# Two-burst shifted scores in softmax attention, and a rearranged autocorrelation tail, in a two-layer decoder

### What does this kernel compute?

```python
x = x + L0_attn(layernorm(x))                # softmax attention
x = x + L0_xattn(layernorm(x), ctx, ctx)     # softmax attention over ctx
x = x + L0_ffn(layernorm(x))
x = x + L1_attn(layernorm(x))                # linear attention with decay
x = x + L1_xattn(layernorm(x), ctx, ctx)     # autocorrelation
x = x + L1_ffn(layernorm(x))                 # mixture of experts

# softmax attention
attn = softmax(einsum('nqhd,nkhd->nqkh', q, k) * scale, axis=-2)
z = einsum('nqkh,nkhd->nqhd', attn, v) @ Wout
# autocorrelation
corr_mean = irfft(rfft(Q) * conj(rfft(K))).mean(axis=-1)
top_w, top_idx = top_k(corr_mean, top_k); top_w = softmax(top_w)
out = sum_i top_w[i] * roll(V, top_idx[i])
out = out @ Wo.T + bo
```

### What was edited?

In a softmax step the shifted scores go in two bursts: row groups 0 and 1, then the second pair of score matmuls of the next step, then row groups 2 and 3. The spreading of the maxima is split into pairs, the round of projections goes between them, and the copy for the mix goes behind all four exponentials. Seven of the variances move from VectorE to POOL.

In the autocorrelation the POOL product of spectra and the value biases move to VectorE. The last output projection of the linear attention, its sum and its variance go later, behind the first group's bias adds. The kernel spectra are read from PSUM, ScalarE copies only half of one, and VectorE does two of the four groups of the odd half. Three of four output biases enter through a one-row matmul. ScalarE normalises the first three groups for the router, from a shift that POOL works out.

```diff
-        def shifted_scores(s):
+        def shifted_scores(s, pair):
             for j in range(J):
-                for g in range(G):
+                for g in (2 * pair, 2 * pair + 1):
                     mm = pe.matmul(bank_t[g][:, j * T:(j + 1) * T], keys(s, g)[:, j, :], queries(s, g),
                                    start=False, stop=(j == J - 1), skip_group_check=True)
...
         for i in range(V):
+            shifted_scores(i, 0)
             if i >= 2:
                 scores(i + 1, 1)
-            shifted_scores(i)
+            shifted_scores(i, 1)
...
-            maxima(i + 1, (0, 1, 2))
+            maxima(i + 1, (0, 1))
             if i in round_at:
                 fill(round_at[i])
+            maxima(i + 1, (2, 3))
             if i >= 1:
                 mix(i)
-            maxima(i + 1, (3,))
...
-                if g == 2 and i >= 1:
-                    copy_mix(i)
+            if i >= 1:
+                copy_mix(i)
...
-            if var_at(i) is not None:
+            if var_at(i) is not None and not late(var_at(i)):
                 vary(var_at(i))
...
+        def spread_of(vg, seqs):
+            pool.wait_ge(stat, Q * (vg + 1))
+            pool.tensor_tensor(dev, st[:, :, 1], st[:, :, 4], ALU.subtract).then_inc(spread, 1)
+            pool.tensor_tensor(var, st[:, :, 2], st[:, :, 5], ALU.add).then_inc(spread, 1)
...
         for g in range(groups):
-            add_biases(g, g % 2)
-            if g + 2 < groups:
-                dve.wait_ge(transformed, Q * (g + 1))
-                au_prepare(g + 2, g % 2)
-            cross(g, g % 2)
-            head_sums(g, g % 2)
+            par = g % 2
+            if g == 1:
+                dve.wait_ge(au_rstd, 2)
+                dve.wait_ge(transformed, 2 * Q)
+                au_prepare(3, 1)
+            add_biases(g, par)
+            if g == 0:
+                finish(B - 1)
+                dve.wait_ge(stat, B)
+                variance(core, dve, LATE, au_var)
+                dve.wait_ge(transformed, Q)
+                au_prepare(2, 0)
+            cross(g, par)
+            head_sums(g, par)
...
-            pool.tensor_tensor(prod[:, par, 0, :, :], q_sp[:, par, :, :], k_sp5[:, par, :, :], ALU.mult)\
-                .then_inc(paired, 1)
...
+        by_head(dve, y_even, in_bank(0, 0), 0, y_even_done)
+        by_head(dve, y_odd, in_bank(1, 0), 0, y_odd_done)
...
-            variance(core, dve, four_seqs(g), ro_var, g)
-            if g >= 1:
-                then.dve_prepare(dve, g - 1)
+            variance(core, dve, four_seqs(g), ro_var, g, half=-0.5)
         then.dve_prepare(dve, groups - 1)
...
+    def act_prepare(act, seqs):
+        for b in range(seqs.start, seqs.stop):
+            act.activation(n[:, b, 0:D], core.x[:, b, :], ACT.Identity, bias=core.dev[:, b:b + 1],
+                           scale=core.rstd[:, b, :]).then_inc(normed, 1)
```

More of the change, by code:

```diff
@@ L84, in four_seqs, with variance @@
     return slice(Q * g, Q * g + Q)
-def variance(core, dve, seqs, s_var, n=0):
+def variance(core, dve, seqs, s_var, n=0, half=0.5):
     st, mean, dev, var = core.stats[:, seqs, :], core.mean[:, seqs, 0], core.dev[:, seqs], core.var[:, seqs]
@@ L136, in __init__ @@
         self.neg_mean = sb("at_neg_mean", [T, B])
+        self.inv_d = sb("at_inv_d", [T, Q])
         self.shift = sb("at_shift", [T, B])
@@ L313, in sync, with late @@
         sp.wait_ge(x_done, V)
+    def late(vg):
+        return GROUPS <= vg < FF + GROUPS - 1
     def gpsimd(pool):
+        def spread_of(vg, seqs):
+            st, dev, var = core.stats[:, seqs, :], core.dev[:, seqs], core.var[:, seqs]
+            mean, half, count = core.mean[:, seqs, 0], core.neg_half[:, seqs], 8 * (vg - GROUPS)
+            pool.wait_ge(stat, Q * (vg + 1))
+            pool.tensor_tensor(dev, st[:, :, 1], st[:, :, 4], ALU.subtract).then_inc(spread, 1)
+            pool.tensor_tensor(var, st[:, :, 2], st[:, :, 5], ALU.add).then_inc(spread, 1)
+            pool.tensor_tensor(mean, st[:, :, 1], st[:, :, 4], ALU.add).then_inc(spread, 1)
+            pool.wait_ge(spread, count + 2)
+            pool.tensor_tensor(dev, dev, half, ALU.mult).then_inc(spread, 1)
+            pool.tensor_tensor(var, var, m.inv_d[:, :], ALU.mult).then_inc(spread, 1)
+            pool.wait_ge(spread, count + 4)
+            pool.tensor_tensor(dev, dev, dev, ALU.mult).then_inc(spread, 1)
+            pool.tensor_tensor(m.neg_mean[:, seqs], mean, half, ALU.mult).then_inc(spread, 1)
+            pool.wait_ge(spread, count + 7)
+            pool.tensor_tensor(var, var, dev, ALU.add).then_inc(spread, 1)
+            pool.wait_ge(spread, count + 8)
         def inverse(vg):
             seqs = slice(Q * (vg % GROUPS), Q * (vg % GROUPS) + Q)
-            pool.wait_ge(varied, 6 * (vg + 1))
+            if late(vg):
+                spread_of(vg, seqs)
+            else:
+                pool.wait_ge(varied, 6 * (vg + 1 if vg < GROUPS else GROUPS + 1))
             pool.tensor_tensor(core.var[:, seqs], core.var[:, seqs], core.eps[:, seqs], ALU.add).then_inc(rstd, 1)
@@ L382, in gpsimd @@
         pool.memset(core.ones[:, :], 1.0).then_inc(made, 1)
+        pool.memset(m.inv_d[:, :], 1.0 / D).then_inc(made, 1)
         pool.wait_ge(ident_in, 16)
         pool.tensor_copy(core.ident_b[:, :], core.ident[:, :]).then_inc(made, 1)
-        pool.wait_ge(made, 4)
+        pool.wait_ge(made, 5)
         inverse(0)
@@ L537, in vary @@
             mean = core.mean[:, seqs, 0]
+            count = 6 * min(vg, GROUPS)
             dve.wait_ge(stat, Q * (vg + 1))
@@ L541, in vary @@
             dve.tensor_tensor(var, st[:, :, 2], st[:, :, 5], ALU.add).then_inc(varied, 1)
-            dve.wait_ge(varied, 6 * vg + 3)
+            dve.wait_ge(varied, count + 3)
             if vg == 0:
@@ L547, in vary @@
                 .then_inc(varied, 1)
-            dve.wait_ge(varied, 6 * vg + 5)
+            dve.wait_ge(varied, count + 5)
             dve.scalar_tensor_tensor(out=var, in0=var, scalar=1.0 / D, in1=dev, op0=ALU.mult, op1=ALU.add)\
@@ L798, in tensor @@
         pe.wait_ge(copied, Q)
-        pe.wait_ge(made, 4)
+        pe.wait_ge(made, 5)
         maxima(0, range(G))
@@ L1002, in linear_and_correlation @@
     (au_var, au_rstd, au_stat, au_normed, transformed, z_copied, projected, k_biased, q_biased, exchanged, crossed,
-     paired, v_copied5, v_biased, summed, corr_done, corr_copied, top, idx, coded, w_sum, w_exp,
-     kernels, k_turned, k_copied, k_spec, k_spec_copied, biased, y_even_done, y_odd_done, o_done,
-     o_copied, wo_done, au_x_done) = core.sems(
+     v_copied5, v_biased, summed, corr_done, corr_copied, ranked, coded, w_sum, w_exp,
+     kernels, k_turned, k_copied, k_spec, k_spec_copied, biased, y_even_done, y_odd_done, y_late_done, o_done,
+     o_copied, wo_done, au_x_done, moved) = core.sems(
         "au",
         "var rstd stat normed transformed z_copied projected k_biased q_biased exchanged crossed "
-        "paired v_copied v_biased summed corr_done corr_copied top idx coded w_sum w_exp kernels "
-        "k_turned k_copied k_spec k_spec_copied biased y_even_done y_odd_done o_done o_copied "
-        "wo_done x_done")
+        "v_copied v_biased summed corr_done corr_copied ranked coded w_sum w_exp kernels "
+        "k_turned k_copied k_spec k_spec_copied biased y_even_done y_odd_done y_late_done o_done "
+        "o_copied wo_done x_done moved")
     groups = B // Q
@@ L1060, in linear_and_correlation, with by_head @@
     kern_t = sb("au_kern_t", [T, BH])
-    k_sp = sb("au_k_sp", [T, 2, B, NH5])
+    k_sp = sb("au_k_sp", [T, B // 2, NH5])
     y_odd = sb("au_y_odd", [T, B, D])
-    def by_head(eng, dst, r, g, done):
+    def by_head(eng, dst, spectrum, g, done):
         seqs = slice(Q * g, Q * g + Q)
-        k = k_sp[:, r, seqs, :].rearrange("p b h -> p (b h)").unsqueeze(2).to_broadcast([T, Q * NH5, D5])
+        k = spectrum.unsqueeze(2).to_broadcast([T, Q * NH5, D5])
         eng.tensor_tensor(dst[:, seqs, :].rearrange("p i (h d) -> p (i h) d", d=D5),
@@ L1070, in by_head, with in_bank @@
             .then_inc(done, 1)
+    def in_bank(r, g):
+        return core.bank[5 + r][:, Q * g * NH5:Q * (g + 1) * NH5]
+    wo_bank = (core.bank[2], core.bank[3], core.bank[7], core.bank[2])
     def sync(sp):
@@ L1146, in vector, with au_prepare @@
         step(B - 2, left=1)
-        def au_prepare(g, par):
-            for i in range(Q):
+        def au_prepare(g, par, which=slice(0, Q)):
+            for i in range(Q)[which]:
                 normalise(core, dve, n_au[:, par, i, :], Q * g + i).then_inc(au_normed, 1)
@@ L1154, in add_biases @@
             if g >= 2:
-                dve.wait_ge(paired, g - 1)
                 dve.wait_ge(exchanged, 2 * (g - 1))
@@ L1162, in cross @@
         def cross(g, par):
+            dve.wait_ge(q_biased, g + 1)
             dve.wait_ge(k_biased, g + 1)
+            dve.tensor_tensor(prod[:, par, 0, :, :], q_sp[:, par, :, :], k_sp5[:, par, :, :], ALU.mult)\
```

(139 more changed lines are left out.)

10 lines of the change are left out of this document (5 added, 5 removed).

### What does the profiler show before the change?

How to read it: one execution, slowest core, us unless ns; L and a number is a source line. 1 busy time by engine, 2 the same in 40 slices (tenths; PEclk the granted TensorE clock), 3 DMA queues, 4 the chain that set the end, 5 groups by cost and what they waited for, 6 DMA issues and landing times.

```text
span 517.0 us, 14259 instructions
## 1 busy us (share of the span) xinstructions
PE 443.5 (86%) x5904; PEld 358.0 (69%) x5904; DVE 352.3 (68%) x894; ACT 249.1 (48%) x534; POOL 231.2 (45%) x261
## 2 busy tenths in 40 slices
PE   2799999999999899899999999895795864999950
PEld 1467778888777676788888888785685643676630
DVE  5656768777888645477777778797896888653114
ACT  4767666667664633666665666353122000444520
POOL 3636667789990443233011113246641102757630
PEclk9799999999999999999999999997798695799995
DMA  7993051220000030030000000000070200234407
GB/s 201 379 369 111 3 165 46 81 84 3 3 3 3 3 107 1 2 99 1 3 1 1 3 2 2 17 28 0 0 247 1 88 2 8 48 116 132 129 25 243
DMA packets 26807, 35.66 MB, mean 69 GB/s; under 512 B 5292, under 2 KB 18808, under 8 KB 26488
## 3 DMA queue, kind: packets, MB, share of 16 engines
q1 hardware_dynamic: 23720, 30.48, 18.0%
q0 software_dynamic: 1280, 2.71, 2.0%
q10 hardware_dynamic: 1744, 1.58, 0.9%
HBM read 29.17 MB, written 5.58 MB: 67 GB/s over the span
## 4 chain that ended last, share of the span: by engine, by line
PE 67%; DVE 22%; issue 4%; DMA 3%; ACT 2%; POOL 1%; SPq 1%; DVEq 0%; ACTq 0%; POOLq 0%
PE bank L1395 9%; PE bank L704 6%; PE bank L710 5%; PE bank L1971 5%; PE bank L730 5%; PE bank L691 4%; PE bank L1963 3%; PE bank L1439 3%; PE bank L785 3%; PE bank L1426 3%; PE bank L1458 3%; PE bank L1468 3%; PE bank L773 2%; DVE at_nmax L554 2%; PE bank L1447 2%
## 5 line engine op out<-in xcount | busy, mean ns | idle before, releaser
L554 DVE TENSOR_REDUCE at_nmax<-bank 128x4 bf16<-128x512 f32 x128 | 82.2, 684 | 29.3 <-PE bank L691 29.3
L473 ACT ACTIVATE at_p<-bank 128x512 f32<-128x512 f32 x128 | 70.5, 607 | 40.3 <-PE bank L710 40.3
L1253 POOL TENSOR_TENSOR li_yT<-li_yT,li_inv 128x512 f32<-128x512 f32 x16 | 20.3, 1268 | 91.7 <-DVE li_inv L1114 91.7
L1802 POOL DMA_INDIRECT mo_rows<-mo_table,mo_src_row x20 | 23.2, 1158 | 43.0 <-DVE mo_dst_row L2136 38.1
L704 PE MATMUL bank<-ident_b,at_nmax 128*128 128x128 bf16 x512 | 40.5, 223 | 0.6 <-ACT at_p L473 0.4
L704 PEld LDWEIGHTS bank<-ident_b,at_nmax 128*128 128x128 bf16 x512 | 32.0, 99 | 10.0 <-ACT at_p L473 7.8
L730 PE MATMUL bank<-at_p,at_v 128*32 128x128 f32 x1024 | 34.6, 276 | 0.5 <-DVE at_o L562 0.5
L154 PE MATMUL bank<-ident_b 128*128 128x128 bf16 x320 | 30.0, 262 | 3.8 <-DVE au_pick L1217 2.0
L1971 PE MATMUL bank<-mo_w,mo_h 128*128 128x128 f32 (+1 forms) x192 | 32.7, 291 | 0.3
L1971 PEld LDWEIGHTS bank<-mo_w,mo_h 128*128 128x128 f32 (+1 forms) x192 | 22.8, 168 | 11.9 <-issue 6.9
L332 POOL TENSOR_TENSOR at_k_j<-at_kT,at_mask 128x512 f32<-128x512 f32 x16 | 16.6, 1039 | 28.4 <-PE bank L710 25.4
(11 more groups left out here) (281 smaller groups left out, 1186.9 us busy)
## 6 DMA issues: line engine op xcount, KB each, us to landing
fo_w<-in_up_stages SPq DMA_DIRECT2D x9, 512.0 KB, 9.9
fo_w<-in_down_stages SPq DMA_DIRECT2D x9, 512.0 KB, 5.1
at_k_ctx<-in_ctx_heads SPq DMA_DIRECT2D x1, 4096.0 KB, 21.5
mo_w<-in_L_ffn_W SPq DMA_DIRECT2D x16, 256.0 KB, 3.2
mo_planes<-mo_zeros SPq DMA_DIRECT2D x1, 2048.0 KB, 7.6
mo_table<-mo_n SPq DMA_DIRECT2D x1, 1088.0 KB, 4.0
x<-in_x SPq DMA_DIRECT2D x4, 256.0 KB, 3.5
au_ctx<-in_ctx SPq DMA_DIRECT2D x4, 256.0 KB, 3.4
```

The source lines that it names most:

```text
L473: act.activation(m.p[:, s % 2, J * g:J * g + J, :], bank_t[g][:, :].rearrange("p (j t) -> p j t", j=J), ACT.Exp, scale=scale).then_inc(exp ...
L554: dve.tensor_reduce(m.nmax[:, s % 2, J * g:J * g + J], bank_s[g % 2][:, :].rearrange("p (j t) -> p j t", j=J), AX.X, ALU.max, negate=True) ...
L1802: pool.indirect_dma_start(out=rows[:, pair, tile, :], out_offset=None, in_=table, in_offset=bass.IndirectOffsetOnAxis(ap=src_row[:, pair, ...
```

### What were the times without the change?

| | before |
|---|---|
| time, median of 3 runs | 518.6 us |
| the profiled execution's time | 518.93 us |
| its span in the trace | 517.0 us |
| PE busy | 443.5 us (86%) |
| DVE busy | 352.3 us (68%) |
| ACT busy | 249.1 us (48%) |
| POOL busy | 231.2 us (45%) |
| mean granted TensorE clock | 0.937 |

### What was expected?

TensorE was taken to bound the softmax attentions and VectorE to lead the autocorrelation's path to the router. 518.6 + 11 for the attentions - 8 for the tail gave about 522 us, range 508 to 533.

### Faster or slower?

Slower: a run takes 2.3% more time than it did.

| | before | after |
|---|---|---|
| time, median | 519.35 us (4 runs) | 532.66 us (4 runs) |
| ratio to before | | 1.0234 (1.019 to 1.0277) |
| the profiled execution's time | 518.93 us | 532.65 us |
| its span | 517.0 us | 530.9 us |
| PE busy | 443.5 us (86%) | 467.3 us (88%) |

The changed kernel is slower by 2.3%. VectorE and POOL have less to do, TensorE 24 us more. Ratios are of the fast executions and not of the medians shown: in the run with one burst, for example, five of ten executions were slow, and the five fast ones have a median of 515.11 us.

What follows compares the result with a forecast made beforehand.

Steps and rivals of the forecast that it cites:

- the softmax attentions: Softmax attentions: the bursts add 16 us in 32 steps, earlier exponentials and variances win back 5; 11 us slower.
- the tail: First bias add of the autocorrelation to the router, led by VectorE: savings there taken together as 8 us.
- The width of a burst: Shifted scores: two row groups overlap only two matmuls, so two bursts cost 1.7 us against 0.91; net 0.5 us a step.
- The win-back in the attentions: Softmax attentions: earlier exponentials and variances on POOL win back at most TensorE's idle 6.2 us, say 5.
- The tail up to the last sum by head: Autocorrelation: without POOL's product two groups of normalisations save about 1.5 us each; group 0 starts some 2 us earlier.
- From there to the first transform back: Autocorrelation: reading the spectra from PSUM gives little; no saving in us was given for this stretch.
- The tail behind the first transform back: Before the router: three normalisation blocks of 1.03 us leave VectorE for ScalarE, saving 3 us.
- The forecast's way to the faster side: Attentions: bursts overlap their neighbours and add nothing, so the tail alone gives about 509 us; faster by over 2% 0.17.

Runs made afterwards that it cites:

- both costs undone: The changed kernel with the shifted scores in one burst again and the router's normalisation of the first three groups back on VectorE: 510.09 us, ratio 0.9805.

### Why was the prediction right in its direction and where it went wrong?

The forecast was 522 us, with a range of 508 to 533, from two terms: the softmax attentions 11 us slower, the tail 8 us faster. The time was 532.66 us, ratio 1.0234: slower, as forecast, but 0.3 us inside the range, and a slowdown of over 2% had been given 0.25 against 0.58 for within 2%. The main cause of the measured slowdown is the split of the shifted scores into two bursts. Put back into one burst, with the rest of the change kept, the kernel took 517.06 us, and the attentions ended 17.4 us earlier. Done alone in the kernel before, the split gave 534.17 us, 2.7% slower.

The stages of the two traces, up to the router's first operation, add up to the 14.0 us by which it came later:

| us | forecast | measured |
|---|---|---|
| two bursts in the attentions | +16 | +17.4 |
| the rest of the change in the attentions | -5 | -4.0 |
| linear attention's end and autocorrelation, up to the last sum by head | -3 - 2 | -4.9 |
| last sum by head to the first transform back | 0 | 0.0 |
| first transform back to the router | -3 | +5.5 |
| sum | +3 | +14.0 |

**The width of a burst: right.** The forecast read from 0.029 us a record in the old burst, against 0.11 for a full-height matmul, that four row groups run at once. It expected 1.7 us for two bursts of two row groups and 0.5 us a step net; measured were 1.68 and 0.56. With both bursts side by side the sixteen matmuls still took 1.35 us against 0.91, so the score pair between them is at most a small part: 0.12 of the 0.56 us. Each row group also writes a PSUM bank of its own, so no run here tells whether the row groups or the banks set the width. The Trainium skill, TensorEngine Tiling (Array Packing), Theoretical Speedup, gives up to four times for a small dimension of 32 and below. This trace agrees: 0.91 us for sixteen matmuls whose full-height price would be 16 x 0.22 = 3.5 us.

**The win-back in the attentions: right in mechanism, slightly large.** The forecast allowed 5 us of the 6.2 in which TensorE idled. The rest of the attention change won 4.0 us with one burst in place. So the attentions lost 17.4 - 4.0 = 13.4 us, where 16 - 5 = 11 had been forecast.

**The tail up to the last sum by head: the size came.** The forecast took 3 us for VectorE's normalisations without POOL's product beside them, and 2 for starting the first group of the autocorrelation before the last output of the linear attention is summed. From the last attention sum to the last sum by head the changed kernel is 4.9 us shorter. How the two terms share this is not shown, since no run undoes one of them alone. Four normalisations did take 1.11 us, against 3.03 for the same four before. But not all that VectorE saved reached the path: the chain of waits runs through TensorE's transforms and projections without a gap from 350.3 to 355.1 us and from 358.6 to 361.1.

**From there to the first transform back: nothing.** It took 13.6 us in both kernels, and little had been forecast. In the profiled execution of the changed kernel the new one-row bias matmuls stand in the chain there: 3.77 us for four, at a granted clock of 0.50. The last transform began 2.35 us behind the start of the last sum by head, against 1.28 before. In the run with the router's normalisation on VectorE the four took 1.98 us at full clock and held nothing back, and the whole stretch took 11.4 us.

**The tail behind the first transform back: the step that failed.** The forecast gave 3 us for moving three blocks of the router's normalisation from VectorE to ScalarE. Up to the last finishing sum the move won 1.7 us; there three of the four sums wait for TensorE's matmul pairs and come 2.68 us apart. Behind the last finishing sum it lost 7.2 us: the router's first operation came after 16.7 us instead of 9.5. So a gain of 3 us was in truth a loss of 5.5, and the tail as a whole won nothing. With the normalisation back on VectorE and the rest kept, the stretch from the first transform back to the router took 22.7 us instead of 28.2, and the kernel 528.51 us.

**Why: ScalarE's own queue, and the clock behind it.** The forecast counted the three blocks as taken off VectorE's path, and did not ask what ScalarE does next. ScalarE also copies each turned group for the router's logits, and in the new program all twelve normalisations stand ahead of the first copy. TensorE then sits nearly idle (0.37 us busy of 2.59), and afterwards its granted clock falls to 0.50, 1.2 GHz, from 398 to 406 us. With 40 idle matmuls in the gap and ScalarE's order kept, the last stretch took 11.8 us at full clock instead of 16.7. So about 4.9 of the 7.2 us are the clock. The other 2.3 are ScalarE's order, its slower normalisation and its wait for POOL, which no run parts. The Trainium skill, TensorE: Matmul & The Clock Gate, What's actually happening, says that the throttled state is the default and activity releases it. The run with the idle matmuls agrees: its clock reads 1.00 through the same logit blocks, and they take 7.8 us instead of 12.7.

With both costs undone, the kernel took 510.09 us, ratio 0.9805. The forecast's way to the faster side named 509 us, from a tail of 8 us alone, which would have been 518.6 - 8 = 510.6. That the two lie so close is partly luck: in this run the attentions gave 3.9 us of it.

### What carries over to other kernels?

Sixteen matmuls of 32 rows took 0.91 us here when they went through all four row groups in turn, and 1.68 us in two bursts of two groups. Splitting them by row group, to release the next engine earlier, is paid for on TensorE, and here TensorE was the limit. Before work moves to an idle engine, read that engine's program behind the new place: here a copy that TensorE waited for stood behind the moved work. Where TensorE goes from a dense stretch into a short wait, look at the granted clock of the stretch that follows.

### What was not expected of the hardware?

A gap of about 2.2 us ahead of the logits, behind a dense stretch at clock 1.00, was followed by some 8 us at clock 0.50 although TensorE was busy all through them (8.00 of 8.00 us from 398 to 406). It made the wait cost 4.9 us beyond its own length. The kernel with one burst, whose logits have the same gap, shows the same: 2.5 us nearly idle, then 12.6 us at a mean of 0.60. The gap alone does not settle it. A gap of 1.24 us at the same place was followed by a clock of 1.00 in the kernel before; one of 1.23 us in the kernel with both costs undone was followed by 0.50 from 378 to 380 us, with TensorE busy for all of the 2 us.

A score matmul pair on two row groups adds only 0.10 us to the chain behind a burst on the other two, where it added 0.31. That hides it but does not save the time: with the pair ahead of both bursts the same work took 1.66 us, and with the pair between them 1.78.
